# A four-layer attention and convolution kernel: another layout of the first attention's row sums, and the scaling and splitting of each block's maxima on another engine

### What does this kernel compute?

```python
# layer 0: quantised projections (32 channels), softmax attention, quantised output with residual
q, k, v = conv1x1(xq, wq, bq), conv1x1(xq, wk, bk), conv1x1(xq, wv, bv)
z = softmax(q.T @ k) @ v
z = fq_act(z, s_in)
x = fq_act(xq + conv1x1(z, wp, bp), s_out)
# layer 1: softmax over exp(-dist_sq / (2 sigma^2)) of 32-channel queries and keys, residual
# layer 2: two 3x3 convolutions with the signs of weights and activations, PReLU
# layer 3: softmax attention with 8-channel queries and keys, gamma * o + x
# fq_act(x, s) = clip(round(x / s), -128, 127) * s
```

### Which lines change?

The lists of layer 0 are laid anew. In the first block, chunks 28 and 29 instead of 21 and 27 go to TensorE. In the second and third block TensorE sums 13 chunks instead of 11 (4, 10, 28, 29 in, 3, 6 out), the DMA chains take 3 and 9 instead of 4 and 10, and 6 instead of 7, and GpSimd keeps 11 chunks instead of 13, the last of them 26 instead of 29. In the last block TensorE's list comes out the same, VectorE has 6 chunks instead of 7, and GpSimd 9 instead of 8. For layers 0 and 3, the own maxima are scaled and split by two instructions of VectorE, in place of three of GpSimd.

```diff
-TENSOR_CHUNKS = {0: [[6, 12, 17, 21, 27, 30, 31]] + [[3, 5, 6, 11, 12, 17, 21, 24, 27, 30, 31]] * (BLOCKS - 2)
-                 + [chunks_where(lambda c: c % 2 or c == CHUNKS - 2)],
+TENSOR_CHUNKS = {0: [[6, 12, 17, 28, 29, 30, 31]] + [[4, 5, 10, 11, 12, 17, 21, 24, 27, 28, 29, 30, 31]] * (BLOCKS - 2)
+                 + [chunks_where(lambda c: c % 2 or c > CHUNKS - 4)],
...
-VECTOR_CHUNKS = {0: [[]] * (BLOCKS - 1) + [[4, 6, 10, 12, 18, 22, 26]],
+VECTOR_CHUNKS = {0: [[]] * (BLOCKS - 1) + [[4, 6, 12, 14, 18, 22]],
...
-QUEUE_CHUNKS = {0: [[[4, 10, 16, 22], [7, 13, 19, 25]]] * (BLOCKS - 1) + [[[], []]],
+QUEUE_CHUNKS = {0: [[[4, 10, 16, 22], [7, 13, 19, 25]]] + [[[3, 9, 16, 22], [6, 13, 19, 25]]] * (BLOCKS - 2) + [[[], []]],
...
-            def own_maxima(L, j):
-
-                pool.wait_ge(greatest_found[L], j + 1)
-                step.do(ts(own8[:, :], own8[:, :], -1.0 / ROW_SCALE, 1.0, ALU.mult, ALU.mult))
-                if j:
-                    pool.wait_ge(rows_ready[L], j)
-                part_own(((own8[:, :], own_parts[L], SHIFT_ROW if L == 3 else 0),)).then_inc(own_ready[L], 1)
...
-                if slot in OWN:
-                    own_maxima(*OWN[slot])
...
                 if j:
                     dve.wait_ge(own_ready[L], j)
+                    dve.wait_ge(rows_ready[L], j)
                 dve.tensor_reduce(own8[:, :], maxes[:, 0:QCHUNKS * groups].rearrange("p (a b) -> p a b", b=groups),
                                   AX.X, ALU.max).then_inc(greatest_found[L], 1)
+                dve.wait_ge(greatest_found[L], j + 1)
+                parts, col = own_parts[L], SHIFT_ROW if L == 3 else 0
+                step.do(ts(parts[:, :, col], own8[:, :], -1.0 / ROW_SCALE, None, ALU.mult))
+                stt(parts[:, :, col + 1], own8[:, :], -1.0 / ROW_SCALE, parts[:, :, col], ALU.mult, ALU.subtract).then_inc(own_ready[L], 1)
```

### Where does the old version spend its time?

How to read it: one execution, slowest core, us unless ns; L and a number is a source line. 1 busy time by engine, 2 the same in 40 slices (tenths; PEclk the granted TensorE clock), 3 DMA queues, 4 the chain that set the end, 5 groups by cost and what they waited for, 6 DMA issues and landing times.

```text
span 810.8 us, 16057 instructions; the slowest of 8 cores (808.4 to 810.8 us)
## 1 busy us (share of the span) xinstructions
PE 737.9 (91%) x6420; PEld 247.3 (31%) x6420; DVE 488.8 (60%) x744; ACT 595.6 (73%) x850; POOL 573.7 (71%) x394
## 2 busy tenths in 40 slices
PE   4789999999979889999999999886899989989997
PEld 1244454454544322222221222331222222222222
DVE  7588978777612364089210032397869879788362
ACT  1477775775778889999999999465757657657683
POOL 8707988688667576699899786500069788799595
PEclk9899999999999999999999999998979999999999
DMA  5101623704600000000000000000008638358241
GB/s 143 34 26 55 120 40 88 139 7 107 124 2 13 11 7 15 1 2 0 1 1 1 0 1 1 1 2 0 0 27 166 121 98 156 72 140 160 53 87 43
DMA packets 15482, 41.80 MB, mean 52 GB/s; under 512 B 2864, under 2 KB 5552, under 8 KB 15408
## 3 DMA queue, kind: packets, MB, share of 16 engines
q0 software_dynamic: 9360, 34.08, 20.0%
q1 hardware_dynamic: 6048, 6.70, 3.0%
HBM read 2.90 MB, written 1.05 MB: 5 GB/s over the span
## 4 chain that ended last, share of the span: by engine, by line
PE 52%; POOL 14%; issue 11%; ACT 11%; DVE 9%; DMA 3%; SPq 0%; ACTq 0%; POOLq 0%; DVEq 0%
PE ps_o L1118 18%; POOL sum_p L693 10%; PE ps_o L1093 8%; PE ps_s L1031 6%; PE ps_s L1064 4%; ACT probs L892 3%; ACT probs L867 3%; PE ps_d L1131 3%; DMA sum_v<-probs 2%; PE ps_m L1031 2%; PE ps_m L1214 2%; DVE sim L1281 2%; DVE maxes L1286 2%; ACT sim L887 1%; PE ps_s L1214 1%
## 5 line engine op out<-in xcount | busy, mean ns | idle before, releaser
L693 POOL TENSOR_TENSOR sum_p<-sum_p,probs 128x1024 f32<-128x1024 f32 x168 | 418.4, 2491 | 60.9 <-ACT probs L892 28.9
L892 ACT ACTIVATE probs<-ps_s 128x512 f32<-128x512 f32 x512 | 275.2, 598 | 120.8 <-PE ps_s L1064 69.0
L1118 PE MATMUL ps_o<-probs,values 128*64 128x512 f32 x1024 | 280.7, 627 | 13.3 <-ACT probs L867 9.1
L1286 DVE TENSOR_REDUCE maxes<-ps_m 128x1 f32<-128x512 f32 x252 | 166.3, 683 | 26.6 <-PE ps_m L1031 14.7
L887 ACT ACTIVATE sim<-ps_s 128x1024 f32<-128x1024 f32 x128 | 130.4, 1097 | 6.6 <-PE ps_s L1064 6.5
L867 ACT ACTIVATE probs<-sim 128x2048 f32<-128x2048 f32 x63 | 125.2, 1988 | 1.9 <-POOL sum_p L693 1.9
L1286 DVE TENSOR_REDUCE maxes<-ps_s 128x1 f32<-128x512 f32 x132 | 90.4, 685 | 20.5 <-PE ps_m L1214 8.1
L1031 PE MATMUL ps_s<-q,k 128*32 128x512 f16 x1024 | 83.6, 382 | 6.0 <-ACT probs L892 4.8
L1093 PE MATMUL ps_o<-probs,values 128*32 128x256 f32 x1024 | 79.2, 379 | 4.6 <-ACT probs L892 4.4
L1118 PEld LDWEIGHTS ps_o<-probs,values 128*64 128x64 f32 x1024 | 51.5, 136 | 101.0 <-issue 56.5
L1064 PE MATMUL ps_s<-q,k 128*128 128x512 f16 x256 | 77.7, 386 | 0.9 <-ACT sim L887 0.7
(11 more groups left out here) (234 smaller groups left out, 840.4 us busy)
## 6 DMA issues: line engine op xcount, KB each, us to landing
sum_v<-probs POOLq DMA_DIRECT2D x65, 512.0 KB, 4.9
xin<-in_x SPq DMA_DIRECT2D x4, 256.0 KB, 7.6
out<-x SPq DMA_DIRECT2D x4, 256.0 KB, 3.5
q<-high SPq DMA_DIRECT2D x28, 32.0 KB, 1.9
k<-high SPq DMA_DIRECT2D x28, 32.0 KB, 1.9
x<-in_convn SPq DMA_DIRECT2D x1, 576.0 KB, 10.2
q<-low SPq DMA_DIRECT2D x14, 32.0 KB, 1.9
k<-low SPq DMA_DIRECT2D x14, 32.0 KB, 1.9
```

Of the source, the lines that this page charges most:

```text
L693: tt(total[:, :], other, probs_of(L, g), ALU.add).then_inc(pool_sum[L], 1)
L892: act.activation(probs_of(L, g)[:, bank(t)], landing(score_bank(L, g, t)), ACT.Exp)\
L1118: mm = pe.matmul(ps_o[half(t), :], values[L][:, c, :], probs_of(L, g)[:, bank(t)], start=(c == 0), stop=(c == CHUNKS - 1))
L1286: dve.tensor_reduce(maxes[:, at:at + 1], landing(max_bank(L, i)), AX.X, ALU.max).then_inc(max_taken[L], 1)
```

### How long did it take before?

| what | value |
|---|---|
| median of 3 runs | 813.12 us |
| profiled execution, its own time | 812.58 us |
| span of its slowest core | 810.8 us |
| PE busy | 737.9 us (91%) |
| ACT busy | 595.6 us (73%) |
| POOL (GpSimd) busy | 573.7 us (71%) |
| DVE (VectorE) busy | 488.8 us (60%) |
| spans of the 8 cores | 808.4 to 810.8 us |
| granted TensorE clock of the 8 cores | 0.974 to 0.978 |

### Did it help?

The edit cost 0.81% of the run time.

The kernel after takes 820.06 us (median of 5 runs, 817.48 to 821.37) beside 813.12 us before (median of 3 runs, 812.83 to 813.62); the ratio is 1.0081, with a 95% interval of 1.0066 to 1.0096. It is slower.

The account below looks back on a forecast made before the run. The prediction took TensorE to bound the time where the change acts in layer 0. Its terms gave 813.1 - 4.0 + 1.7 - 0.4 = 810.4 us, stated as 810.7 since part of the stall may return, range 808.0 to 813.6 us.

Parts of the forecast that it names:

- The splitting on VectorE has one instruction and one hand-over fewer: Own maxima's splitting, moved to VectorE: perhaps 0.4 us goes of TensorE's single 1.7 us wait for GpSimd's parts.
- the rows are not what TensorE waits for at block ends: At block ends other than the one with the 1.7 us wait, TensorE does not wait for the rows; no gain counted.
- The wait of the probabilities' buffer for the DMA chain behind GpSimd's rounding: Layer 0, second and third block: chunk 10's late DMA costs TensorE about 2 us a block; removing it saves 4 us.
- Four more chunks of ones on TensorE cost 1.7 us: Layer 0, two more chunks a block for TensorE's sums: 0.43 us a chunk, 1.7 us added in full to TensorE's path.
- the earlier last sum gives nothing: Block ends: GpSimd finishes its last sum earlier, but TensorE's waits there name ScalarE, so nothing was counted.
- The rival that the forecast named: DMA stall moves to another chunk, TensorE regains nothing and pays 1.7 us: 814.8 us; chance of slower by over 0.2%: 0.11.

### Why was the prediction wrong?

The forecast was 810.7 us, within 808.0 to 813.6 us, and faster; measured were 820.06 us, slower than the 813.12 us before by a ratio of 1.0081 (1.0066 to 1.0096).

**The main cause.** The scaling and splitting of layer 3's own maxima on VectorE collides with GpSimd's adds. The first of the two instructions (8 columns, 0.2 us when free) is held until the running add ends, so the second becomes ready in the same 0.01 us as GpSimd's next add of 128x1024. At 14 of 24 block ends of layer 3 VectorE lost and took 3.2 us instead of 0.20 us; TensorE then idled 2.7 to 4.6 us for its rows and the maxima behind them, and after 13 of the 14 ran on at a lowered clock (0.50 to 0.52 for 6 us after each on the slowest core). On the slowest core the time from the last block of layer 0 to the last of layer 3 grew from 528.8 to 546.4 us, three collisions for 17.6 us. With the old lists and the splitting on VectorE alone, the kernel took 827.47 us (before: 812.75). With the splitting left where the change put it and GpSimd made to wait for it in layer 3, it took 805.44 us, ratio 0.9909 (0.9885 to 0.9933), and the second instruction 0.2 us at all 24 block ends.

The Trainium skill says of this, in "SBUF — State Buffer", section "Who interferes with whom", that VectorE and GpSimd share a second pair of SBUF ports under an exclusive lock, held for a whole instruction, and that on VectorE an instruction with two SBUF inputs and a `tensor_scalar` in a two-port mode ask for it. The traces agree: both held instructions end 0.05 us after a GpSimd add, 1.26 and 3.19 us long, while the `tensor_reduce` just ahead of them keeps its 0.22 us with an add running. That it is this lock, and in which mode the first instruction ran, no run here shows by itself.

**"The splitting on VectorE has one instruction and one hand-over fewer, perhaps 0.4 us of TensorE's wait goes."** This step failed, by sign and by size: it had a gain of 0.4 us, and beside the 805.46 us of the new lists alone the splitting costs 14.6 us. It counted instructions and hand-overs and took their durations as free of what the other engine does. Where no add ran beside the two instructions, ahead of layer 3, it came out: there TensorE's wait for the parts fell from 1.75 to 1.31 us on every core. The reading that the rows are not what TensorE waits for at block ends was right of the kernel before (1.6 us of waiting at all block ends of layer 3) and was carried over to a kernel in which the rows come 3 us later.

**"The wait of the probabilities' buffer for the DMA chain behind GpSimd's rounding costs TensorE 2 us a block, 4 us in all."** Right in mechanism and size: with only that part of the lists, and the new lists of the last block, the kernel took 809.27 us, 4.1 us less than before (ratio 0.9947, 0.9931 to 0.9962). The waits for the chain in the second and third block were gone, and each block was 1.8 us shorter.

**"Four more chunks of ones on TensorE cost 1.7 us, the earlier last sum gives nothing, as TensorE's waits at block ends name ScalarE."** The second half failed. With only the block ends changed the kernel took 809.30 us, 4.1 us less (ratio 0.9948, 0.9930 to 0.9966), with the four chunks in it. If they cost the 1.7 us, which was not measured apart, the earlier end gave 5.8 us. The wait named ScalarE, but ScalarE was late with copies of rows whose parts GpSimd makes behind its adds: TensorE stood 2.45 us before the third block's end and had a granted clock of 0.63 for the next 3 us. This stop was on all eight cores before and on none with the block ends changed, and the third block was 4.2 us shorter. One name back from the wait was not far enough, and the lowered clock behind the stop was not read.

**The sum.** All lists together are worth 7.3 us (805.46 beside 812.75 us), where the forecast had 2.3. The splitting then turned this gain into a loss of 6.9 us (820.06 beside 813.12). The rival that the forecast named, a wait of the DMA chains moved to another chunk and the whole gain lost, did not occur: on the slowest core layer 0 was 9.0 us faster. In small it did: near the first block's end, where two other chunks go to TensorE, ScalarE now waits 2.5 us for a chain on that core. The measured time lies on that rival's side, but for another reason.

### What carries over to other kernels?

Before small work is moved to VectorE beside a GpSimd that runs long elementwise adds, look at what its instructions read: here one of 8 columns with two SBUF inputs took as long as the other engine's instruction. The same splitting in GpSimd's own queue did not collide with its adds (805.46 us with the new lists); if such work has to move, hold GpSimd back for it (805.44 us). And when a change makes equal cores unequal, list the same instruction on every core: a duration that is either 0.2 or 3.2 us tells more than any mean.

### What did the runs show of the hardware?

- VectorE and GpSimd were ready within 0.01 us of each other behind the end of one GpSimd add: VectorE went first at 10 of 24 block ends of layer 3 and GpSimd at 14, with start times in the trace that do not tell them apart (630.93 and 630.94 us held, 630.11 and 630.12 us not held). Two splitting instructions in layer 0 that started 0.11 and 0.16 us behind an add's start ended 0.05 us behind its end, 2.3 and 2.2 us long. The time held is inside the recorded duration of the instruction, not in the idle time before it, so a view of waits does not name it.
- Stops of the same length were followed by different clocks. A stop of 2.68 us was followed by a granted clock of 0.50 on core 5 (754 to 760 us) and 1.00 on core 7 (752.4 to 758.4 us); one of about 4.1 us by 0.52 on core 5 and 0.72 on core 7 (634.5 to 640.5 us). So three collisions cost 17.6 us on core 5 and 10.1 us on core 7, where the time from layer 0's last copy to layer 3's is 539.5 us after and 529.4 us before.
